# Logits of two heads in one matmul of 128 stacked rows

**Profiler page.** The page is one execution under the profiler, slowest core; times in us unless marked ns, Lnnn a source line. Parts: engine busy times, 40 slices in busy tenths (PEclk is TensorE's granted clock), DMA queues, the critical chain, the costliest instruction groups (busy, mean ns, idle before and its releaser), DMA issues.

```text
span 1949.6 us, 51981 instructions
## 1 busy us (share of the span) xinstructions
PE 1711.4 (88%) x17309; PEld 1426.8 (73%) x17309; DVE 1329.4 (68%) x4615; ACT 969.5 (50%) x2803; POOL 1067.6 (55%) x1772
## 2 busy tenths in 40 slices
PE   3799999999899999999999999999999986457665
PEld 2588888878788888788878888788888864246554
DVE  5467777767677777777777777777777765345554
ACT  2355555555455555555555555555555543123332
POOL 2214555555455555555555555555555543568887
PEclk8899999999999999999999999999999997678999
DMA  4001100010000100000100000000000000157886
GB/s 127 8 14 21 21 17 16 19 19 19 19 19 19 19 19 18 20 19 19 17 18 19 18 19 19 19 19 19 19 19 19 18 13 13 45 134 189 199 204 147
DMA packets 97569, 80.15 MB, mean 41 GB/s; under 512 B 33836, under 2 KB 95225, under 8 KB 97529
## 3 DMA queue, kind: packets, MB, share of 16 engines
q1 hardware_dynamic: 68856, 60.46, 11.2%
q0 software_dynamic: 28672, 19.18, 5.4%
HBM read 51.63 MB, written 27.95 MB: 41 GB/s over the span
## 4 chain that ended last, share of the span: by engine, by line
PE 57%; issue 14%; DVE 12%; ACT 7%; POOL 5%; DMA 2%; another core or an unknown queue 1%; POOLq 1%; SPq 0%; DVEq 0%; ACTq 0%
PE bank L1055 16%; PE bank L964 7%; PE ps_m L964 4%; PE ps_yo L1067 4%; PE ps_lg L1111 4%; ACT p L787 3%; PE ps_lg L964 3%; PE ps_tr L986 3%; PE ps_yo L964 3%; PE ps_pt L1126 3%; PE bank L1041 2%; PE ps_pt L964 2%; DVE h_l L1532 1%; PE ps_lg L1020 1%; DMA xg<-xrows,gid 1%
## 5 line engine op out<-in xcount | busy, mean ns | idle before, releaser
L574 POOL DMA_INDIRECT table<-toki,slot x512 | 518.9, 1013 | 242.0 <-issue 196.7
L518 POOL TENSOR_TENSOR pool_pad<-pad_in 128x1 f32<-128x1 f32 x456 | 115.1, 252 | 398.4 <-PE ps_lg L1111 175.4
L787 ACT ACTIVATE p<-ps_lg,rmax 128x77 f32<-128x77 f32 x1024 | 234.7, 348 | 141.3 <-DVE rmax L1597 132.2
L1055 PE MATMUL bank<-h_h,wb 128*128 128x256 f16 x2048 | 266.7, 273 | 3.8 <-DVE h_l L1532 2.0
L1055 PE MATMUL bank<-h_l,wb 128*128 128x256 f16 x2048 | 266.1, 273 | 0.0
L1055 PEld LDWEIGHTS bank<-h_l,wb 128*128 128x128 f16 x2048 | 200.8, 98 | 24.2 <-issue 0.6
L1055 PEld LDWEIGHTS bank<-h_h,wb 128*128 128x128 f16 x2048 | 193.4, 98 | 27.4 <-DVE h_l L1532 2.6
L590 POOL TENSOR_TENSOR rs<-nt,minushalf 128x2 f32<-128x2 f32 x128 | 92.3, 721 | 180.0 <-DVE nt L1501 168.5
L1532 DVE SCALAR_TENSOR_TENSOR h_l<-bank,h_h 128x512 f16<-128x512 f32 x256 | 175.1, 684 | 14.1 <-ACT h_h L768 9.3
L1597 DVE TENSOR_REDUCE rmax<-ps_lg 128x8 f32<-128x616 f32 x128 | 101.7, 795 | 86.5 <-PE ps_lg L1111 84.8
L773 ACT ACTIVATE h_h<-bank 128x512 f16<-128x512 f32 x128 | 76.9, 601 | 122.7 <-PE bank L1055 122.7
(11 more groups left out here) (287 smaller groups left out, 4629.1 us busy)
## 6 DMA issues: line engine op xcount, KB each, us to landing
ew<-in_egu_w SPq DMA_DIRECT2D x64, 256.0 KB
xrows<-xr SPq DMA_DIRECT2D x32, 320.0 KB
x<-in_x SPq DMA_DIRECT2D x32, 256.0 KB
out<-x SPq DMA_DIRECT2D x32, 256.0 KB
table<-toki,slot POOLq DMA_INDIRECT x512
ew<-in_edown_w SPq DMA_DIRECT2D x64, 128.0 KB
ctx<-in_ctxT SPq DMA_DIRECT2D x32, 77.0 KB, 2.0
stage_b<-in_k SPq DMA_DIRECT2D x1, 1024.0 KB, 8.0
```

The source lines that it names most:

```text
L518: return g.tensor_tensor(pool_pad[:, site:site + 1], pad_in[:, :], pad_in[:, :], ALU.mult)
L574: g.indirect_dma_start(out=table, out_offset=bass.IndirectOffsetOnAxis(ap=slot[:, t, k:k + 1], axis=0), in_=toki[:, t:t + 1], in_offset=No ...
L787: ins = a.activation(p32[:, h * S2:(h + 1) * S2], ps_lg[:, h // HB, h % HB * S2:(h % HB + 1) * S2], ACT.Exp, bias=rmax[r % 2][:, h:h + 1])
L1055: ins = mm(two(bank[j % 2])[:, m % 2, :], wb1[:, k, m * P:(m + 1) * P], hp[:, k, :], start=(i == 0 and k == 0), stop=(i == 1 and k == FK - 1))
```

**Timings so far.**

| what | value |
|---|---|
| time, median of 3 | 1945.65 us |
| profiled execution, its own time | 1951.37 us |
| its span | 1949.6 us |
| mean granted TensorE clock | 0.964 of full speed |
| TensorE busy over the span | 1711.4 us (88%) |
| VectorE, ScalarE, GpSimd busy | 1329.4, 969.5, 1067.6 us |
| 1000 to 1100 us (in the loop): TensorE, VectorE, ScalarE, GpSimd busy | 97.14, 75.68, 57.44, 55.70 us |

**Computes.**

```python
x = x + tanh(g_xattn[0]) * attention0(layernorm(x), ctx)       # relu attention over 77 keys
x = x + tanh(g_ffn[0])   * ffn0(layernorm(x))                  # 512 -> 1024 -> 1024 -> 256, weights +-1
x = x + tanh(g_xattn[1]) * attention1(layernorm(x), ctx)
x = x + tanh(g_ffn[1])   * experts(layernorm(x))               # shared expert + 64 experts, top 8

def attention1(q, kv):
    qp = q @ Wq.T
    idx = argmax(qp @ kv.T, axis=-1)                # per token the best of 77 context rows
    mem = kv[idx]                                   # so many memory rows are copies of one
    mk, mv = split(mem @ Wkv.T)                     # one key and value head of 16 features
    logits = einsum('bhld,bmd->bhlm', heads(qp), mk) / sqrt(16)      # 16 heads
    return merge(softmax(logits) @ mv) @ Wc.T
```

**Modification.** The queries' high and low halves go from SBUF to DRAM and come back as `qs`, in which a column of 128 rows holds, for two heads, 32 rows each of high, low and high halves and 32 rows of the constant 65504. `kb` has the keys in the same order: high, high, low, and in the last 32 rows -65504 where the count is 0. One matmul of 128 rows then makes two heads' logits with all three products and the mask. In the last layer of ffn0 the sum runs block by block with the high and low half of each, so that the wait for the last pair of blocks stands ahead of the sixth of eight. Waits follow the new reuse of buffers, and on every engine some pieces change places.

```diff
-        kb_h, kb_l = sb("kb_h", [P, HB, S2], F16), sb("kb_l", [P, HB, S2], F16)
+        kb = sb("kb", [P, 2, S2], F16)                 # BIG = 65504.0, PR = 2 * DH
+        qs = sb("qs", [P, HB, C2, S], F16)
...
+            def stack_queries(b):                      # SyncE, first piece of each pass of the loop
+
+                sp.wait_ge(qp_hi, b + 1)
+                w(sp, qs_in, 16 * 3 * b)
+                w(sp, lg_rdy.sem, lg_rdy.nth(3, b - 1))
+                sp.dma_start(qrows[0], qp_h[:, :, :].rearrange("p c n -> p (c n)")).then_inc(qh_out, 16)
+                sp.wait_ge(qp_lo, b + 1)
+                sp.dma_start(qrows[1], qp_l[:, :, :].rearrange("p c n -> p (c n)")).then_inc(ql_out, 16)
+                sp.wait_ge(qh_out, 16 * (b + 2))
+                for at in (0, 2):
+                    sp.dma_start(qs[at * PR:(at + 1) * PR, :, :, :].rearrange("i p c n -> i p (c n)"),
+                                 qrows[0].rearrange("(p i) n -> i p n", p=HB)).then_inc(qs_in, 16)
+                sp.wait_ge(ql_out, 16 * (b + 2))
+                sp.dma_start(qs[PR:2 * PR, :, :, :].rearrange("i p c n -> i p (c n)"),
+                             qrows[1].rearrange("(p i) n -> i p n", p=HB)).then_inc(qs_in, 16)
...
-                g.tensor_tensor(kb_h[:, :, :], kr_h[:, :].unsqueeze(1).to_broadcast([P, HB, S2]), hm, ALU.mult).then_inc(kb_ok, 1)
-                g.tensor_tensor(kb_l[:, :, :], kr_l[:, :].unsqueeze(1).to_broadcast([P, HB, S2]), hm, ALU.mult).then_inc(kb_ok, 1)
+                g.tensor_tensor(kb[0:2 * PR, :, :], kr_h[0:2 * PR, :].unsqueeze(1).to_broadcast([2 * PR, 2, S2]),
+                                pairmask[0:2 * PR, :].unsqueeze(2).to_broadcast([2 * PR, 2, S2]), ALU.mult).then_inc(kb_ok, 1)
...
@@ ScalarE: c_qp, c_pt
                 act.wait_ge(qp_rdy, b + 1)
+                if not isinstance(b, int) or b:
+                    act.wait_ge(ql_out, 16 * (b + 1))
+                    act.wait_ge(qh_out, 16 * (b + 1))
...
                 act.wait_ge(pt_rdy.sem, pt_rdy.nth(k, b))
+                if k % 2 == 0:
+                    w(act, av_rdy.sem, av_rdy.nth(k // 2 - 1, b) if k else av_rdy.nth(3, b - 1))
...
@@ TensorE: b_l2
-                    pe.wait_ge(l1_lo.sem, l1_lo.nth(3, b))
+                    pe.wait_ge(l1_lo.sem, l1_lo.nth(2, b))
                     w(pe, pt_lo_ok.sem, pt_lo_ok.nth(7, b - 1))
-                for i, hp in enumerate((h1_h, h1_l)):
-                    for k in range(FK):
+                for k in range(FK):
+                    if t == 0 and k == FK - 2:
+                        pe.wait_ge(l1_lo.sem, l1_lo.nth(3, b))
+                    for i, hp in enumerate((h1_h, h1_l)):
                         ins = mm(two(ps_yo)[:, t, :], hp[:, k, t * P:(t + 1) * P], wb2[:, k, :],
...
@@ TensorE: c_lg
-                    pe.wait_ge(kb_ok, 2 * b + 2)
+                    pe.wait_ge(kb_ok, b + 1)
                     pe.wait_ge(mrow_ok, b + 1)
+                    pe.wait_ge(qs_in, 16 * 3 * (b + 1))
                 else:
                     pe.wait_ge(p_ok.sem, p_ok.nth(r - 1, b))
                 tt = slice(t * P, (t + 1) * P)
-
-                for i, (keys, queries) in enumerate([(mrow, None), (kb_h, qp_h), (kb_l, qp_h), (kb_h, qp_l)]):
-                    for g_ in range(2):
-                        rows = slice(g_ * 64, (g_ + 1) * 64)
-                        ins = mm(ps_lg[:, g_, 0:HB * S2], row0[rows, :] if queries is None else queries[rows, c, tt], keys[rows, :, :],
-                                 start=(i == 0), stop=(i == 3))
+                for p in range(HB):
+                    ins = mm(ps_lg[:, p // 2, p % 2 * 2 * S2:(p % 2 + 1) * 2 * S2], qs[:, p, c, tt], kb[:, :, :], start=True, stop=True)
                 ins.then_inc(lg_rdy.sem, 1)
...
@@ TensorE: order in first(n), second(n) (c = n-1, m = n+1)
                 if on(c):
+                    c_vb(c)
                     c_lg(0, c)
-                    c_vb(c)
                 if on(n):
                     b_l1(0, n)
                     b_l1(1, n)
                 if on(c):
+                    c_lg(1, c)
                     c_pt(0, c)
-                    c_lg(1, c)
                     c_pt(1, c)
...
-                    c_lg(3, c)
                     c_pt(4, c)
                     c_pt(5, c)
+                    c_lg(3, c)
                 if on(n):
                     b_l1(4, n)
-                if on(c):
+                    b_l1(5, n)
+                if on(c):
+                    c_pt(6, c)
                     c_av(2, c)
-                if on(n):
-                    b_l1(5, n)
-                if on(c):
-                    c_pt(6, c)
+                if on(m):
+                    a_kv(m)
+                if on(c):
                     c_pt(7, c)
...
@@ VectorE: c_counts
+                v.tensor_tensor(kb[2 * PR:3 * PR, :, :], kr_l[2 * PR:3 * PR, :].unsqueeze(1).to_broadcast([PR, 2, S2]),
+                                pairmask[2 * PR:3 * PR, :].unsqueeze(2).to_broadcast([PR, 2, S2]), ALU.mult)
                 dve.wait_ge(cnt_rdy, b + 1)
-                v.tensor_scalar(mrow[:, :, :], ps_tr[:, 2 * P:2 * P + S2].unsqueeze(1).to_broadcast([P, HB, S2]),
-                                0.0, NEG, ALU.is_equal, ALU.mult).then_inc(mrow_ok, 1)
+                v.tensor_scalar(kb[3 * PR:P, :, :], ps_tr[3 * PR:P, 2 * P:2 * P + S2].unsqueeze(1).to_broadcast([P - 3 * PR, 2, S2]),
+                                0.0, -BIG, ALU.is_equal, ALU.mult).then_inc(mrow_ok, 1)
```

More of the change, by code:

```diff
@@ L34 @@
 HS = 1.0 / 32
-NEG = -1e30
+BIG = 65504.0
+PR = 2 * DH
 XD = 4
@@ L93, in build @@
 def build(nc, x, ctxT, maskT, g_xattn, g_ffn, wq0, wk0, wv0, bq0, bk0, bv0, k0, k1, k2, s0, s1, s2,
-          wqT1, wkvT1, wcT1, gates_w, sgu_w, sdown_w, egu_w, edown_w, out, xrows, table):
+          wqT1, wkvT1, wcT1, gates_w, sgu_w, sdown_w, egu_w, edown_w, out, xrows, table, qrows):
     es = ExitStack()
@@ L135, in build @@
         headmask = sb("headmask", [P, HC])
-        halfmask = sb("halfmask", [P, HB])
+        pairmask = sb("pairmask", [P, 2])
         pad_in = sb("pad_in", [P, 1])
@@ L271, in build @@
         e_w = split_in[0:XD]
+        qh_out, ql_out = split_in[XD:XD + 2]
         bools_ok = sem("bools_ok")
@@ L292, in build @@
         handoff, kb_ok, ctx_hi = sem("handoff"), sem("kb_ok"), sem("ctx_hi")
-        qp_rdy, qp_hi, qp_lo = sem("qp_rdy"), sem("qp_hi"), sem("qp_lo")
+        qp_rdy, qp_hi, qp_lo, qs_in = sem("qp_rdy"), sem("qp_hi"), sem("qp_lo"), sem("qs_in")
         am_rdy, hot_ok, c_dve = sem("am_rdy"), sem("hot_ok"), sem("c_dve")
@@ L305, in build @@
         ac_hi, ac_lo = many("ac_hi", 4), many("ac_lo", 4)
-        dn_rdy, x4_ok, x4_out, tok_ok = sem("dn_rdy"), sem("x4_ok"), sem("x4_out"), sem("tok_ok")
+        dn_rdy, x4_ok, x4_out = sem("dn_rdy"), sem("x4_ok"), sem("x4_out")
         e_x, e_out = sems("e_x", XD), sems("e_out", 2)
@@ L418, in _ @@
             sp.dma_start(table.rearrange("(e c) o -> e (c o)", c=CAP), sent[:, :]).then_inc(table_dma, 16)
-            sp.wait_ge(consts2, 30)
+            sp.wait_ge(consts2, 28)
             for k in range(3):
@@ L426, in _, with body @@
             load_split(8)
[L427 to L436, removed]
-            with sp.Fori(3, NB - 2) as n:
[L438 to L444, removed]
+            def body(n):
+                if on(n - 1):
+                    stack_queries(n - 1)
+                if on(n - 2):
+                    store_x4(n - 2)
+                    store_rows(n - 2)
+                if on(n + 2):
+                    load_ctx(n + 2)
+                    load_x(n + 2)
+            for n in range(-1, 3):
+                body(n)
+            with sp.Fori(3, NB - 2) as n:
+                body(n)
+            for n in range(NB - 2, NB + 1):
+                body(n)
             store_rows(NB - 1)
@@ L470, in _ @@
             g.memset(before16[:, :], 1.0).then_inc(consts2, 1)
-            g.memset(row0[:, :], 0.0).then_inc(consts2, 1)
             g.memset(headmask[:, :], 1.0).then_inc(consts2, 1)
             g.memset(wide[:, :], 0.0).then_inc(consts2, 1)
-            pool.wait_ge(consts2, 5)
+            pool.wait_ge(consts2, 4)
             g.affine_select(out=ident[:, :], in_=ident[:, :], compare_op=ALU.not_equal, fill=1.0,
@@ L486, in _ @@
                             base=P, pattern=[[-1, 3 * P]], channel_multiplier=1).then_inc(consts2, 1)
-            pool.wait_ge(consts2, 10)
+            pool.wait_ge(consts2, 8)
             g.affine_select(out=headmask[:, :], in_=headmask[:, :], compare_op=ALU.is_gt, fill=0.0,
                             base=DH, pattern=[[DH, HC]], channel_multiplier=-1).then_inc(consts2, 1)
[L490 to L493, removed]
+            pool.wait_ge(consts2, 9)
+            g.tensor_tensor(headmask[:, 0:HB], headmask[:, 0:HB], headmask[:, HB:HC], ALU.add).then_inc(consts2, 1)
+            pool.wait_ge(consts2, 10)
```

(94 more changed lines are left out.)

23 lines of the change are left out of this document (removed).

**Predicted.** The prediction took TensorE to bound the steady loop. From 1945.65 us it took 45 (logits) and 10 (last layer's wait) and added 10 (trip through DRAM): about 1900 us, between 1872 and 1935 us.

**After the run.** Run time went up by 6.3%.

The changed kernel takes 2073.07 us (median of 10 runs, 2068.04 to 2081.47) against 1949.83 us of the kernel before in the same rounds (10 runs, 1943.88 to 1962.81): ratio 1.0634, 95% interval 1.0608 to 1.0659. It is 123 us slower, where 46 us less had been forecast. The table sets the profiled executions side by side.

A forecast was written before the change was run, and what follows sets the result against it.

The forecast's parts named there:

- the new order of pieces: Changed places of pieces on the engines: counted as nothing in the forecast's sum.
- A step of logits: TensorE's four logit steps a batch: 0.63 us each to become 0.28, saving 0.35, 128 times, 45 us in all.
- The last layer's wait: TensorE's 0.55 us wait for the last low half: to go, at most 18 us over 32 batches, 10 counted.
- The trip through DRAM: Store and load of the queries before the logits: a little over 5 us, waiting 0.3 us a batch, 10 us lost.
- The strongest way to the other side: Three transfers in a row land 7.5 us after the low halves, 80 us lost, about 1970 us; slower overall given 0.12.

**Why the prediction was wrong.**

**The main cause.** GpSimd's scatters are indirect DMAs of 1.0 us each, in groups mostly 0.3 us apart. They hold back many of the semaphore raises, the signals that a result is ready, which TensorE makes while they run; the held raises come out together, half of them 0.45 to 0.68 us after the last scatter of the group. VectorE and ScalarE then start 1 to 2 us late on results that have long been there, and TensorE waits for them later. The change brought more of TensorE's raises into the time of scatters, the gaps inside a group included (410 between 250 and 1500 us, 256 before), and more of these came late (289, against 77): 230 raises were late by over 1 us, against at most 28 before. With the scatters left out of both kernels, the changed one took 1812.4 us and the kernel before 1859.2 us: the change is then 46.8 us faster. With them it is 123.2 us slower. By these four times the scatters cost 261 us after and 91 us before; 170 us more, less 46.8 us, are the 123.2 us. The sizes are not exact, as the times come from two sets of runs: beside the kernels without scatters the kernel before took 1976.4 us in place of 1949.8. That it is the DMAs and not GpSimd's time is shown by a run in which each scatter gave way to an ordinary GpSimd instruction as long (1.015 us): 1811.6 us, no late raise.

**The forecast counted the new order of pieces as nothing. This is the step that failed.** It looked at what each piece costs and at which data it waits for, and gave no reason for leaving the order out. The order also decides which raises fall into the scatters, as it moves pieces of TensorE and scatters alike: 320 of 1058 raises came late, against 184 of 1143 before. The kernel before with only the new order of pieces and its two waits was slower by 6.8% (2105.5 us), as much as the whole change. Without scatters the order costs little, as the changed kernel is then the faster one. The converse holds in part: the stacked logits with the old order lost 2.2% (2018.1 us), and not the gain that a fault of the order alone would have left. A shorter logit step also shifts every piece behind it, and with it the raises; 210 of 1084 were late there, and 41.2 us of waits for the stacked queries came on top. How that loss divides between the two is not known.

**A step of logits was to save 0.35 us, 45 us in all.** Right: 0.36 to 0.37 us in the traces (0.63 to 0.26 or 0.27 us), 46 to 47 us. That the whole change gains 46.8 us where no scatter disturbs it is in part luck, as other gains and losses cancel there.

**The last layer's wait was to go, worth 10 us.** It now stands behind six of the eight blocks, ahead of the seventh. The wait went: 18.0 us in 31 times before, one of 3.4 us after; without scatters 18.5 us in 32 times, and none after. But without scatters the whole change gains no more than the logits do, so no 10 us arrived on top: TensorE waits anew for the value rows and the expert rows (12.9 and 12.8 us in 31 times each, where the kernel before without scatters shows 4.6 us for the expert rows). These are 21 us more, against the 18.5 us that went; which of them ate the gain was not tried.

**The trip through DRAM was taken at a little over 5 us, costing 0.3 us a batch, 10 us.** From the end of the low halves to the last landing it took 4.2 to 4.8 us in nearly all passes of the kernel without scatters, so somewhat less; the logits start 5.05 us after. It costs 2.0 us there, and 15.5 us in the changed kernel, where 10 of the 32 trips took 7.0 to 11.8 us. The page "DMA: Bandwidth & Descriptors" of the Trainium skill, section "Anatomy of one DMA — SWDGE (gpsimd) path", gives about 2.0 us fixed for one DMA on GpSimd's path, mostly until the write is confirmed. Two in a row on SyncE's queue come out in this trace at about twice that figure.

**The strongest way to the other side** was named as a trip of 7.5 us that makes TensorE wait 2.5 us a batch, 1970 us. The time did end on that side and 100 us further, but by another way: by the landings on record trips of 7 us and more came in 10 of 32 batches, and TensorE's waits for the stacked queries make 15.5 us in all. The forecast had no line for a wait that no data and no engine's load explains, although the trace of the kernel before could show it: 184 of 1143 raises were late in it too.

**Left open.** Why the chip holds these raises back was not found; the traces show only when. Nor is it clear why before mostly the second of two close scatters held raises, and after the first as well. Some passes of 54 to 60 us have stalls of 4 to 8 us: the matmul of a block ended at 1042.95 us, and its raise came at 1047.08 us. The last scatter had ended 1.07 us before that matmul, and after 1042.50 us the next landings of scatters on record are at 1047.02 to 1047.32 us, together with the raise. These stalls vanish with the scatters, but how they hang together was not isolated. The old order with the stacked logits was not run without scatters, nor the new order on one engine at a time.

**What to carry to other kernels.**

Before pieces are moved on TensorE or GpSimd, look in the trace at where its semaphore raises fall against GpSimd's indirect DMAs: an engine that starts over 1 us after its input's last matmul, with nothing busy in between, may be waiting for a raise that is held, and the record of the semaphore tells. In this loop of 512 small scatters the order of pieces alone was worth 6.8%, and the gain reckoned from durations came only without the scatters. Leaving the scatters out for one run tells at once how much of the time hangs on them (here 261 us of 2073) and what a change is worth without them.

**What was not expected of the hardware.**

An indirect DMA issued by GpSimd can delay another engine's signals, and not its work: five raises of TensorE, late by 1.08 to 2.16 us, came within 0.21 us of one another, 0.39 us after the second of two scatters, while TensorE went on with its matmuls and VectorE and ScalarE raised on time. An ordinary GpSimd instruction of the same length does nothing of the kind (0 of 1270 raises late). Two scatters in a batch, 0.3 us apart, cost 1.3 us a batch where the raises of attention fall into them.

The page "TensorE: Matmul & The Clock Gate" of the Trainium skill, section "The cost: per-tile semaphore tail", says that where every tile's matmul raises a semaphore, the raises go out one by one, at 26.3 ns each by its fit. The raises of this burst also came one by one, but 40 to 60 ns apart, and this measurement decides for such a burst.
